# A gated cross-attention block with experts: a new attention loop, scores once, as one full fp32 matmul per 32-row tile

## The chip, the cores and the metric

One NeuronCore of a Trainium2 chip runs the whole program. The metric is the device time of one execution in microseconds, as the median of timed runs. TensorE (PE, with its weight loads listed as PEld), VectorE (DVE), ScalarE (ACT), GpSimd (POOL) and the queue of SyncE (SP) run side by side, each in the order of its own program, and wait for each other on semaphores.

## The reference

There are 64 batches of 128 tokens by 128 channels, each with a context of 77 rows by 64. Everything is fp32.

```
LN(x) = (x - mean) / sqrt(var + 1e-5)
q = LN(x) @ Wq + bq;  k = ctx @ Wk + bk;  v = ctx @ Wv + bv      # 16 heads of 8 channels
a = softmax(q_h @ k_h.T / sqrt(8))                               # per head, 128 x 77
x = x + tanh(g_xattn) * (concat_h(a @ v_h) @ Wo + bo)
gates = softmax(LN(x) @ Wg + bg); top 2 of 8 experts, weights normalised
x = x + tanh(g_ffn) * sum_e w_e * (gelu(LN(x) @ W1[e] + b1[e]) @ W2[e] + b2[e])
```

## The kernel before, in words

The program has five parts, one after another: a prologue, the attention loop, the routing, the dispatch of rows to experts, and the experts with the final sum. The change rewrites the first two; the other three keep their instructions.

**Prologue.** SP loads the context four batches at a time and x eight batches at a time. PE turns the context (L1041) and multiplies it into values (L1050), ScalarE and VectorE split every value into three bf16 parts (L610, L728 to L732), and the parts of all 64 batches lie in one big buffer, `vparts`, that shares its memory with the later expert weights (`arena`, L106 to L109). VectorE takes the statistics of all of x (L758). SP then writes zeros over the 9.3 MB table `routed` in memory, and after that two more DMAs write one 4-byte spare row number into each of its rows (L378 to L384). Behind these on the same queue stand the loads of each batch's value parts, `v_now` (L389).

**Attention loop.** `steps` (L295) runs one step for each of the 64 batches, two to a turn of the hardware loop, with ten steps before and after written out. In step k the engines work on several batches at once, so that each batch passes through some nine steps. For one batch:

- PE makes keys and queries three times over, for a high, a low and a third part (L1135, L1172: full fp32 matmuls of 96 weight columns), and ScalarE, VectorE and GpSimd form the parts (L652, L658, L818, L528). GpSimd spreads the keys of 4 heads into a block form, `km`, with a mask (L548).
- PE makes the scores of 4 heads at once with queries as rows (L1093, fp32r, 308 columns); VectorE takes the maxima (L789). These scores only serve the maxima.
- PE makes the scores again, head by head and turned, so that context rows are partitions (`scores_t`, L1080), and subtracts the maxima by a second matmul (L1082).
- ScalarE takes the exponentials twice, to fp32 and to fp16 (L639), and VectorE subtracts the fp16 part to get a second fp16 part (L781).
- PE multiplies both parts with the three value parts (`weighted`, L1111, L1113, 16 + 16 small matmuls), VectorE adds the three sums (L809), divides (L833, L840); PE turns the result and projects it (L1124, L1131).
- The second layer norm and the gate's logits follow (L859, L798, L505 to L517, L665, L1166, L1160, L829).

What sets the order is each engine's program order as written in `step`, and the semaphore waits inside it. For instance, `scores` waits for the maxima of the group before, since one PSUM bank holds one group:

```
at(pe, max_done, 4 * b + g)
nc.tensor.matmul(s_ps[:, 0:GW], qst[:, v, g, :], ...)
```

**After the loop.** VectorE finds the top two experts (from L875), PE counts (L1188, L1189), VectorE and GpSimd write each row to its experts' places (L946 to L950, L564), and the experts run 72 tiles of 256 rows (L1196 to L1220, L708, L1002, L576).

Of the kernel before, what the change touches and what calls it, by code (L numbers as in the profile page):

```python
# [7 lines left out]
F16 = mybir.dt.float16  # L24
# [9 lines left out]
GH = 4  # L34
TERMS = 3
ROWS = TERMS * GH * DK
VW = 27
# [8 lines left out]
def flamingo(nc, x, ctx_in, g_xattn, g_ffn, Wq, bq, Wk, bk, Wv, bv, Wo, bo, Wg, bg, W1, b1, W2, b2, out):  # L46
    B, T, D = x.shape
    KV, DC = ctx_in.shape[1:]
    NG = HEADS // GH
    CB = 4  # L50
    LOADS = 8
    XB = B // LOADS
    GW = GH * KV
    HALF = HEADS // 2
    SCALE = float(1.0 / (DK ** 0.5))
# [9 lines left out]
    O_GATE = HEADS * VW  # L65
# [3 lines left out]
    BUNDLE = O_B2 + D  # L69

    es = ExitStack()
    with es:
# [3 lines left out]
        expert_out = nc.dram_tensor("expert_out", (2 * B * T + TILES * TILE, D), F32, kind="Internal").ap()  # L76
# [23 lines left out]
        mean = sb("mean", [T, B, 2])  # L100
        rstd = sb("rstd", [T, B])
        shift = sb("shift", [T, B])
        half_power = sb("half_power", [T, B])
        early_ctx = sb("early_ctx", [128, B * KV])
        ctxT = early_ctx[:, :]
        arena = sb("arena", [128, max(B * HEADS * VW // 2, E * (BUNDLE + F))])  # L106
        vparts = arena[0:KV, 0:B * HEADS * VW // 2].bitcast(BF16).rearrange("p (b c) -> p b c", b=B)
# [4 lines left out]
        ctxT_now = sb("ctxT_now", [128, 2, CB * KV])  # L112
        v_rest = sb("v_rest", [KV, 2, CB * D])
        stats = sb("stats", [T, 6])
        moments = sb("moments", [T, 2, 2])

        xn = sb("xn", [T, 2, D])
        xnT = sb("xnT", [D, 2, T])
        xn2 = sb("xn2", [T, 2, D])
        v_now = sb("v_now", [KV, 2, HEADS * VW], BF16)  # L120
        xn2T = sb("xn2T", [D, 2, T])
        norm_consts = sb("norm_consts", [T, 2])
        norm2_tmp = sb("norm2_tmp", [T, 2])
        kst = sb("kst", [ROWS, 2, NG, KV], F32R)
        km = sb("km", [128, 2, NG, GH, KV], F32R)
        qb = sb("qb", [ROWS, NG, T])
        qst = sb("qst", [128, 2, NG, T], F32R)
        mx = sb("mx", [T, 2, HEADS], F32R)
        early_p = sb("early_p", [128, 2 * HEADS * T])
        p32 = early_p[0:KV, :].rearrange("p (u h q) -> p u h q", u=2, q=T)  # L130
        p1 = sb("p1", [KV, 2, HEADS, T], F16)
        p2 = sb("p2", [KV, 2, HEADS, T], F16)
        osum = sb("osum", [T, 2, HEADS, DK + 1])
        rden = sb("rden", [T, 2, HEADS])
        cc = sb("cc", [T, 2, D])
        ccT = sb("ccT", [D, 2, T])
# [15 lines left out]
        row_stats = scan[:, 0, :, 0:6]  # L152
# [12 lines left out]
        zeros = sb("zeros", [128, SUB * (D + 1)])  # L165
        spare_row = sb("spare_row", [128, TILES, SUB], I32)
# [15 lines left out]
        wbuf = part(early_ctx, 0, 2, BUNDLE)  # L182
        hT = part(early_ctx, 2 * BUNDLE, 2, FC, TILE)
        nrow = part(early_ctx, 0, ROWS_DEEP, 2, D + 1)

        early_km = km[:, :, :, :, :].rearrange("p u g h k -> p (u g h k)")
        early_qst = qst[:, :, :, :].rearrange("p u g t -> p (u g t)")
        w1_now = part(early_km, 0, 2, F)
        w1_low_now = part(early_km, 2 * F, 2, F)
        xgT = part(early_qst, 0, 2, TILE)  # L190
        xgT_low = part(early_qst, 2 * TILE, 2, TILE)
        yb = part(early_p, 4 * TILE, 2, SUB, D)
        xg = part(early_p, 6 * TILE, 2, SUB, D + 1)
        picked = part(early_ctx, 0, PICKS, RB, 2 * D)

# [1055 lines left out]
```

## Time and profile before

| | us |
|---|---|
| median of 3 timed runs (1162.77 to 1164.50) | 1163.92 |
| span of the profiled execution (its own time: the page gives no other) | 1206.5 |
| PE busy in it | 788.5 |
| VectorE busy | 865.6 |
| ScalarE busy | 570.3 |
| GpSimd busy | 712.0 |

The profiled execution is 42.6 us longer than the median. "Busy" is the time in which an engine has any instruction running; a line such as L781 names the line of the kernel that issued an instruction. The duration of one matmul includes its way through the array, so that matmuls that follow each other overlap in the records: the price of one in a stream is the distance between two starts. The page cuts the span into 40 slices, and its granted clock (PEclk) is a share of TensorE's full 2.4 GHz.

### The profile page before, as it was taken

The page shows a single profiled execution, that of the slowest core. Times are in us where ns is not written, and L with a number is a line of the kernel's source. Part 1 is how long each engine was busy: PE and PEld are TensorE (multiplying, and loading weights), DVE is VectorE, ACT ScalarE, POOL GpSimd, SP SyncE. Part 2 cuts the span into 40 slices and gives each one's busy share as a digit, 9 for nine tenths or more (in the row PEclk, how much of TensorE's full clock was granted, in tenths as well). Part 3 has the DMA queues.
Part 4 walks back from the last instruction along what each step waited for, and adds up shares of the span by engine and source line. Part 5 has one row for each costly group of instructions (what it writes and reads, how often), then busy time and mean ns, then how long its engine had stood idle before and what let it go on. Part 6 is the DMA issues. An engine that isn't in the chain of part 4 may idle for free.

```text
span 1206.5 us, 28014 instructions
## 1 busy us (share of the span) xinstructions
PE 788.5 (65%) x8178; PEld 716.5 (59%) x8178; DVE 865.6 (72%) x2094; ACT 570.3 (47%) x1120; POOL 712.0 (59%) x819
## 2 busy tenths in 40 slices
PE   3761898888888888888888200000059999999940
PEld 3651787878777777777776100000059999999930
DVE  4951999999999999999998641222246666666648
ACT  3441677776767776767675200000035554555510
POOL 8160677777777777777775156667635555555530
PEclk9665989898989999999997555555569999999975
DMA  4699000000000000000000711111112222222249
GB/s 106 182 226 9 8 11 7 7 9 7 9 7 9 7 9 7 7 9 7 9 7 8 227 36 47 46 46 53 42 47 70 74 72 69 68 73 70 70 130 316
DMA packets 97985, 66.89 MB, mean 55 GB/s; under 512 B 38186, under 2 KB 91563, under 8 KB 97963
## 3 DMA queue, kind: packets, MB, share of 16 engines
q1 hardware_dynamic: 79946, 44.37, 16.8%
q0 software_dynamic: 8704, 17.91, 4.5%
q10 hardware_dynamic: 9312, 4.34, 1.2%
q8 instruction: 11, 0.18, 0.1%
q14 instruction: 12, 0.09, 0.0%
HBM read 30.66 MB, written 31.67 MB: 52 GB/s over the span
## 4 chain that ended last, share of the span: by engine, by line
DVE 31%; issue 25%; PE 24%; DMA 7%; DVEq 5%; POOL 4%; SPq 2%; ACT 1%; POOLq 0%; ACTq 0%
PE pair_ps L1220 11%; DVE p L781 8%; DVE mx L789 5%; DMA routed<-zeros 3%; DVE cc L840 3%; PE st_ps L1209 3%; PE st_ps L1211 2%; DVE qb L850 2%; PE st_ps L1210 2%; POOL routed L564 2%; DVE kst L818 2%; PE misc_ps L1196 2%; DMA v_now<-arena 2%; DVE xs L1028 2%; DMA routed<-early_ctx,slot_now 1%
## 5 line engine op out<-in xcount | busy, mean ns | idle before, releaser
L781 DVE TENSOR_TENSOR p<-early_p,p 77x512 f16<-77x512 f32 x256 | 255.7, 1018 | 1.9
L548 POOL TENSOR_TENSOR km<-kst,headmask 96x616 fp32r<-96x616 f32 x128 | 180.4, 1428 | 103.7 <-DVE kst L818 75.0
L576 POOL DMA_INDIRECT expert_out<-early_p,row_now x144 | 142.3, 988 | 137.5 <-DVE early_p L1002 90.2
L564 POOL DMA_INDIRECT routed<-early_ctx,slot_now x128 | 126.5, 988 | 85.4 <-issue 42.6
L1080 PE MATMUL st_ps<-qst,km 128*77 128x128 f32 x1024 | 175.6, 250 | 0.9 <-DVE mx L789 0.9
L1082 PE MATMUL st_ps<-neg_ident,mx 128*77 128x128 f32 x1024 | 173.8, 249 | 0.0
L1196 PE MATMUL misc_ps<-ident,early_p 128*128 128x128 f32 x144 | 30.2, 292 | 208.2 <-DMA early_p<-routed 200.2
L1080 PEld LDWEIGHTS st_ps<-qst,km 128*77 128x77 f32 x1024 | 163.4, 167 | 1.3 <-DVE mx L789 1.3
L1082 PEld LDWEIGHTS st_ps<-neg_ident,mx 128*77 128x77 f32 x1024 | 162.3, 166 | 0.1
L699 ACT ACTIVATE qst<-misc_ps 128x256 fp32r<-128x256 f32 x72 | 27.9, 387 | 258.2 <-PE misc_ps L1196 252.5
L1093 PE MATMUL pair_ps<-km,qst 128*128 128x308 f32 x256 | 105.8, 413 | 62.3 <-DVE mx L789 60.6
L1196 PEld LDWEIGHTS misc_ps<-ident,early_p 128*128 128x128 f32 x144 | 16.6, 144 | 216.1 <-issue 212.9
L708 ACT ACTIVATE early_ctx<-st_ps,early_ctx 128x256 f32<-128x256 f32 x288 | 113.3, 479 | 64.5 <-remote 22.7
L1220 PE MATMUL pair_ps<-early_ctx 128*128 128x128 f32 x1152 | 140.9, 276 | 3.2 <-ACT early_ctx L708 3.2
L789 DVE TENSOR_REDUCE mx<-pair_ps 128x4 fp32r<-128x308 f32 x256 | 115.7, 452 | 34.6 <-PE pair_ps L1093 32.0
L1220 PEld LDWEIGHTS pair_ps<-early_ctx 128*128 128x128 f32 x1152 | 134.8, 192 | 4.7 <-ACT early_ctx L708 4.6
L639 ACT ACTIVATE p<-st_ps 77x1024 f16<-77x1024 f32 x128 | 128.9, 1007 | 0.0
L639 ACT ACTIVATE early_p<-st_ps 77x1024 f32<-77x1024 f32 x128 | 123.5, 1006 | 6.6 <-PE st_ps L1082 5.6
L946 DVE TENSOR_SCALAR early_ctx<-xs,rstd,shift 128x256 f32 (+1 forms) x64 | 27.2, 425 | 113.1 <-DMA routed<-early_ctx,slot_now 66.5
L1093 PEld LDWEIGHTS pair_ps<-km,qst 128*128 128x128 f32 x256 | 50.9, 199 | 89.9 <-DVE mx L789 82.6
L1111 PE MATMUL av_ps<-v_now,p 77*128 77x27 bf16 x1024 | 69.5, 177 | 41.9 <-DMA v_now<-arena 26.0
L528 POOL TENSOR_TENSOR qst<-qb,qst 32x512 fp32r<-32x512 f32 x64 | 81.7, 1277 | 21.6 <-ACT qst L652 13.8
(158 smaller groups left out, 2062.7 us busy)
## 6 DMA issues: line engine op xcount, KB each, us to landing
routed<-zeros SPq DMA_DIRECT2D x1, 9288.0 KB, 36.8
early_p<-routed SPq DMA_DIRECT2D x72, 129.0 KB
early_ctx<-expert_out SPq DMA_DIRECT2D x16, 512.0 KB, 6.0
v_now<-arena SPq DMA_DIRECT2D x64, 65.0 KB
xs<-in_x SPq DMA_DIRECT2D x8, 512.0 KB, 3.9
arena<-in_L_ffn_W SPq DMA_DIRECT2D x2, 2048.0 KB, 11.3
out_x<-xs ACTq DMA_DIRECT2D x16, 256.0 KB, 6.1
expert_out<-early_p,row_now POOLq DMA_INDIRECT x144
```

The costliest lines, as they stand in the source:

```text
L528: nc.gpsimd.tensor_tensor(rows, qb[32:64, :, :], rows.bitcast(F32), ALU.subtract).then_inc(q_done, 1)
L548: nc.gpsimd.tensor_tensor(km[0:ROWS, u, gs], kst[:, u, gs].bitcast(F32).unsqueeze(2).broadcast_to([ROWS, NG // 2, GH, KV]), headmask[:, :] ...
L564: nc.gpsimd.indirect_dma_start(out=routed, out_offset=bass.IndirectOffsetOnAxis(ap=slot_now[:, u, c:c + 1], axis=0), in_=nrow[:, u, c, :], ...
L576: nc.gpsimd.indirect_dma_start(out=expert_out, out_offset=bass.IndirectOffsetOnAxis(ap=row_now[:, u, s_:s_ + 1], axis=0), in_=yb[:, u, s_, ...
L639: nc.scalar.activation(dst[:, v, half * HALF:(half + 1) * HALF, :], st_ps[0:KV, half, :, :].rearrange("p a (h q) -> p (a h) q", q=T), ACT. ...
L708: nc.scalar.activation(hT[:, v, c, :], st_ps[:, v, c // 2, (c % 2) * TILE:(c % 2 + 1) * TILE], ACT.Gelu_apprx_tanh, bias=wbuf[:, v, O_B1 + ...
L781: nc.vector.tensor_tensor(p2[:, v, hs, :], p32[:, v, hs, :], p1[:, v, hs, :], ALU.subtract).then_inc(p2_done, 1)
L789: nc.vector.tensor_reduce(mx[:, 1 - u, g * GH:(g + 1) * GH], s_ps[:, 0:GW].rearrange("p (h k) -> p h k", h=GH), AX.X, ALU.max).then_inc(ma ...
L1080: nc.tensor.matmul(dst, km[:, u, h // GH, h % GH, :], qst[:, u, h // GH, :], start=True, stop=False)
L1082: last = nc.tensor.matmul(dst, mx[:, u, h:h + 1].broadcast_to([T, KV]), neg_ident[:, :], start=False, stop=True)
L1093: nc.tensor.matmul(s_ps[:, 0:GW], qst[:, v, g, :], km[:, v, g].rearrange("p h k -> p (h k)"), start=True, stop=True).then_inc(s_done, 1)
L1220: last = nc.tensor.matmul(pair_ps[:, u, s_ * D:(s_ + 1) * D], hT[:, u, c, s_ * 128:(s_ + 1) * 128], wbuf[:, u, O_W2 + c * D:O_W2 + (c + 1) ...
```

## The change

The attention part is rewritten, most of the prologue moves into its loop, and the experts' part only gets buffers of its own. What the new kernel does for one batch:

- **Queries and keys once.** `qst` and `km` are fp32 without parts. One matmul makes the queries of a batch (128 weight columns, 128 columns), one makes the keys of four batches (308 columns).
- **Scores once, as one full fp32 matmul per 32-row tile.** Heads 4t to 4t+3 have their 32 channels on partitions 32t to 32t+31. Each of four matmuls uses only those 32 rows and gives the scores of four heads (4 x 78 columns) in a PSUM bank of its own.
- **Maxima subtracted in place.** VectorE takes the maxima of 8 heads at a time from two banks; PE adds `-max` to the same banks (fp32r, 312 columns each). ScalarE takes the exponential once, to fp32, 8 heads at a time.
- **Weights turned on PE.** The exponentials of 8 heads are turned by five transposes (two heads' first 64 context rows in each of four, and the last 13 rows of all 8 heads in the fifth). ScalarE copies three of them out of PSUM, VectorE two.
- **Block-diagonal values.** Each turned chunk meets a block-diagonal value matrix of 18 columns, and the rest one of 72 columns: 5 full fp32 matmuls for 8 heads.
- **Both layer norms in one chain.** The statistics of batch k+1's first norm and of batch k-4's second norm go through VectorE and GpSimd together. One shared set of turns, copies and projections serves queries, output and gate.
- **Context work spread.** Every four steps handle the next four batches' context, one phase a step: turn, keys, paired values, rest values.
- **Clearing and loads.** `routed` is cleared by two DMAs on ScalarE's queue at step 6 that carry the spare row numbers with them; the one-number-per-row DMAs are gone, and so are `vparts` and the `v_now` loads. The small weights are loaded from ScalarE's queue. The expert weights, whose memory is no longer shared, do not wait for the loop's end.
- **The loop** has 4 steps ahead for the first context, then 8 steps to a turn of the hardware loop.

The new PE step, which sets the order of work there. b is the batch; the old `scores`, `scores_t` and `weighted` are removed. Left out in the last part are the bodies of three blocks: under `has_quad`, the phase of the context (4 transposes, or 1 matmul of `wk` with 308 columns, or 4 matmuls of `ctx_pairs` with `wv`, or 4 of `ctx_rest` with `wv`); after `weighted(0)`, one transpose each of `xn` for the queries, `cc` for the output and `xn` for the gate; after `weighted(1)`, one matmul each with `wq`, `wo` and `wg`, which wait for ScalarE's copy `tT` of the turned three.

```diff
-                def scores_t(half):
-                        nc.tensor.matmul(dst, km[:, u, h // GH, h % GH, :], qst[:, u, h // GH, :],
-                                         start=True, stop=False)
...
+                def scores(x):
+                    b = k - 1
+                    v = (u - 1) % 2
+                    if x == 0:
+                        pe.wait_ge(qh_done, b + 1)
+                        pe.wait_ge(km_done, b + 1)
+                    at(pe, exp_done, 2 * b + (x - 1))
+                    for t in range(2 * x, 2 * x + 2):
+                        rows = slice(32 * t, 32 * t + 32)
+                        last = nc.tensor.matmul(s_ps[:, t, 0:CH * LK], qst[rows, v, :],
+                                                km[rows, v].rearrange("p r k -> p (r k)"), start=True, stop=True)
+                    last.then_inc(s_done, 1)
+                def less_maxima(x):
+                    b = k - 1
+                    pe.wait_ge(max_done, 2 * b + (x + 1))
...
+                    for t in range(2):
+                        last = nc.tensor.matmul(
+                            s_ps[:, 2 * x + t, 0:CH * LK], neg_ident[:, :],
+                            mx[:, x, t * CH:(t + 1) * CH].unsqueeze(2).broadcast_to([T, CH, LK]),
+                            start=False, stop=True, skip_group_check=True)
+                    last.then_inc(less_done, 1)
+                def turn_weights(b, x):
+                    pe.wait_ge(exp_done, 2 * b + (x + 1))
+                    at(pe, ptA_sb, 2 * b + x)
+                    for c in range(3):
+                        last = nc.tensor.transpose(pair_ps[:, 0, c * T:(c + 1) * T], p[:, x, c * T:(c + 1) * T],
+                                                   ident[:, :])
+                    last.then_inc(ptA_ps, 1)
+                    at(pe, ptB_sb, 2 * b + x)
+                    nc.tensor.transpose(pair_ps[:, 1, 0:T], p[:, x, 3 * T:4 * T], ident[:, :])
+                    nc.tensor.transpose(pair_ps[0:RR, 1, T:2 * T], p[:, x, 4 * T:4 * T + RR], ident[:, :]).then_inc(ptB_ps, 1)
+                def weighted(x):
+                    b = k - 2
...
+                    pe.wait_ge(ptA_sb, 2 * b + (x + 1))
+                    pe.wait_ge(ptB_sb, 2 * b + (x + 1))
+                    base = x * HALF * VC
+                    nc.tensor.matmul(av_ps[:, base:base + HALF * VC], pt[0:RR, x, 4 * T:5 * T], v_rest[:, buf, j, x, :],
+                                     start=True, stop=True)
+                    for c in range(CH):
+                        last = nc.tensor.matmul(av_ps[:, base + c * 2 * VC:base + (c + 1) * 2 * VC],
+                                                pt[:, x, c * T:(c + 1) * T], v_pairs[:, buf, j, x * CH + c, :],
+                                                start=False, stop=True, skip_group_check=True)
+                    last.then_inc(av_done, 1)
...
+                if has(k, 1):
+                    scores(0)
+                if has_quad(k):
...
+                if has(k, 2):
+                    turn_weights(k - 2, 1)
+                    weighted(0)
...
+                if has(k, 1):
+                    less_maxima(0)
+                    scores(1)
+                if has(k, 2):
+                    weighted(1)
...
+                if has(k, 1):
+                    less_maxima(1)
+                    turn_weights(k - 1, 0)
```

ScalarE and GpSimd. ScalarE's order in a step is: the context's copy, `turned(k-2, 1)`, the copy `tT`, `exponentials(0)`, the queries' copy with bias, `exponentials(1)`, `turned(k-1, 0)`. GpSimd's is: the power for `rstd`, `km` with the head mask (128 x 308), `scaled` (128 x 256), `xn` (128 x 256), and `xs + bo_rows` (128 x 128).

```diff
+                def exponentials(x):
+                    b = k - 1
+                    act.wait_ge(less_done, 2 * b + (x + 1))
+                    at(act, ptB_ps, 2 * b + (x - 1))
...
+                    nc.scalar.activation(p[:, x, 0:HALF * HI].rearrange("q (t r k) -> q t r k", t=2, k=HI),
+                                         scores[:, :, :, 0:HI], ACT.Exp, scale=SCALE)
+                    nc.scalar.activation(p[:, x, HALF * HI:HALF * KV].rearrange("q (t r k) -> q t r k", t=2, k=RK),
+                                         scores[:, :, :, HI:KV], ACT.Exp, scale=SCALE).then_inc(exp_done, 1)
+                def turned(b, x):
+                    act.wait_ge(ptA_ps, 2 * b + (x + 1))
+                    at(act, av_done, 2 * b + (x - 1))
+                    nc.scalar.activation(pt[:, x, 0:3 * T], pair_ps[:, 0, 0:3 * T], ACT.Copy).then_inc(ptA_sb, 1)
...
+                    if k == 6:
+                        act.wait_ge(const_made, ALL_CONSTS)
+                        for v in range(2):
+                            act.dma_start(routed.rearrange("(i u p s) d -> u p i (s d)", u=2, p=128, s=SUB)[v],
...
+                    nc.gpsimd.tensor_tensor(rstd[:, k + 1, :], var_eps[:, :], half_power[:, :],
+                                            ALU.pow).then_inc(rstd_done, 1)
...
```

VectorE. Its order in a step is: the maxima for x = 0, the context's copy (64 or 104 x 512, in two of four steps), the copy of turned weights for the batch before, two bn_aggr, `var_eps`, the maxima for x = 1, `shift`, the reciprocal and `cc` from `av_ps`, `xs`, the logits, two bn_stats, the copy of turned weights for this batch's x = 0, and in one step of four two copies of 65 x 512 and 65 x 416.

```diff
-                    nc.vector.tensor_tensor(p2[:, v, hs, :], p32[:, v, hs, :], p1[:, v, hs, :],
-                                            ALU.subtract).then_inc(p2_done, 1)
...
+                    nc.vector.tensor_reduce(
+                        mx[:, x, :],
+                        s_ps[:, 2 * x:2 * x + 2, 0:CH * LK].rearrange("q t (r k) -> q t r k", k=LK)[:, :, :, 0:KV],
+                        AX.X, ALU.max).then_inc(max_done, 1)
...
+                    nc.vector.tensor_copy(pt[:, x, 3 * T:5 * T], pair_ps[:, 1, 0:2 * T]).then_inc(ptB_sb, 1)
...
```

## Rows read from the trace of the kernel before

**Rows 1.** Stages: us, five engines' busy us and counts, PEclk, DMA share, GB/s.

```profile
0.00:66.50 66.50, 35.48 (x200) 32.13 (x200) 47.22 (x123) 23.11 (x53) 37.81 (x35) 0.75 0.59 154
66.50:97.00 30.50, 19.96 (x135) 16.82 (x135) 14.61 (x24) 14.49 (x25) 15.72 (x14) 0.72 1.08 174
97.00:118.60 21.60, 1.11 (x33) 1.11 (x34) 0.00 (x0) 0.00 (x0) 0.00 (x0) 0.50 1.46 9
118.60:673.80 555.20, 470.81 (x5649) 414.96 (x5649) 530.55 (x1066) 387.99 (x679) 389.62 (x499) 0.93 0.04 13
```

**Rows 2.** Timeline of VectorE at the end of the attention loop.

```profile
673.58 0.17 DVE L829 TENSOR_TENSOR logits<-av_ps,bg_rows 128x8 f32<-128x8 f32 x1 [1.61 <-PE av_ps L1160]
```

**Rows 3.** Timeline of PE, same matmul one step apart: start, us, line, [idle<-releaser].

```profile
402.63 0.41 PE L1093 MATMUL pair_ps<-km,qst 128*128 128x308 f32 x1 [0.86 <-DVE mx L789]
...
411.40 0.41 PE L1093 MATMUL pair_ps<-km,qst 128*128 128x308 f32 x1 [0.86 <-DVE mx L789]
```

**Rows 4.** Groups by line, VectorE: busy, mean ns | idle before, releaser.

```profile
L781 DVE TENSOR_TENSOR p<-early_p,p 77x512 f16<-77x512 f32 x256 | 255.7, 1018 | 1.9
...
L789 DVE TENSOR_REDUCE mx<-pair_ps 128x4 fp32r<-128x308 f32 x256 | 115.7, 452 | 34.6 <-PE pair_ps L1093 32.0
...
L1002 DVE TENSOR_TENSOR early_p<-pair_ps,early_ctx 128x256 f32<-128x256 f32 x72 | 30.6, 424 | 55.8 <-PE pair_ps L1220 54.4 <-issue 0.8
...
L803 DVE TENSOR_TENSOR xs<-pair_ps,xs 128x128 f32 x54 | 15.7, 291 | 3.2
...
L891 DVE TENSOR_REDUCE row_stat<-onehot 128x64 f32<-128x512 f32 x2 | 1.4, 686 | 0.1
```

**Rows 5.** Waits: who waited for whom, us, times, longest.

```profile
PE pair_ps L1093 <- DVE mx L789: 60.6, 96, 0.9
```

**Rows 6.** Timeline of SP's queue before the loop.

```profile
87.40 9.52 SPq L383 DMA_DIRECT2D routed<-spare_row  x2
96.97 22.48 SPq L389 DMA_DIRECT2D v_now<-arena  x3
```

**Rows 7.** Timeline in the loop: weight loads and matmuls of one form.

```profile
403.01 0.96 PEld L1172 LDWEIGHTS misc_ps<-xnT,wq 128*96 128x96 f32 x8
...
406.95 0.75 PEld L1135 LDWEIGHTS misc_ps<-early_ctx,wk 128*96 128x96 f32 x8 [0.24 <-issue]
...
409.05 0.40 PE L1093 MATMUL pair_ps<-km,qst 128*128 128x308 f32 x1
...
409.29 0.22 PE L1080 MATMUL st_ps<-qst,km 128*77 128x128 f32 x1
```

**Rows 8.** Timeline in the expert tiles: weight loads.

```profile
951.31 0.25 PEld L1196 LDWEIGHTS misc_ps<-ident,early_p 128*128 128x128 f32 x2
...
951.89 0.19 PEld L1209 LDWEIGHTS st_ps<-qst,km 128*128 128x128 f32 x1
...
952.01 0.19 PEld L1210 LDWEIGHTS st_ps<-qst,km 128*128 128x128 f32 x1
```

**Rows 9.** Chain of waits, longest pieces: start, us, what.

```profile
50.60 36.78 DMA routed<-zeros
...
953.24 1.78 PE pair_ps L1220 x16
```

**Rows 10.** Groups by line, ScalarE and GpSimd.

```profile
L548 POOL TENSOR_TENSOR km<-kst,headmask 96x616 fp32r<-96x616 f32 x128 | 180.4, 1428 | 103.7 <-DVE kst L818 75.0 <-PE st_ps L1082 28.7
...
L639 ACT ACTIVATE p<-st_ps 77x1024 f16<-77x1024 f32 x128 | 128.9, 1007 | 0.0
...
L708 ACT ACTIVATE early_ctx<-st_ps,early_ctx 128x256 f32<-128x256 f32 x288 | 113.3, 479 | 64.5 <-remote 22.7 <-DVE early_ctx L1010 20.0 <-PE st_ps L1211 19.4
...
L509 POOL TENSOR_TENSOR rstd<-norm_tmp,half_power 128x1 f32 x54 | 30.0, 555 | 13.6 <-POOL norm_tmp L505 13.6
```

**Rows 11.** Timeline of ScalarE at the start.

```profile
3.19 0.45 ACTq L587 DMA_DIRECT2D gate<-in_g_ffn  x1
...
3.67 1.28 ACT L589 ACT_TABLE_LOAD   x1 [3.67 <-issue]
```

More of the change, by code:

```diff
@@ L99, in flamingo @@
         xs = sb("xs", [T, B, D])
[L100 to L107, printed above, removed]
+        arena = sb("arena", [128, E * (BUNDLE + F)])
         experts = arena[:, 0:E * BUNDLE].rearrange("p (e c) -> p e c", e=E)
@@ L358, in _ @@
+            load_ctx(0, 0)
             load_x(0)
-            for t in range(TERMS):
-                sp.dma_start(wq3[:, :, 32 * t:32 * t + 32],
-                             Wq.rearrange("d (g i) -> d g i", g=NG)).then_inc(weights_in, 16)
-                sp.dma_start(wk3[0:DC, :, 32 * t:32 * t + 32],
-                             Wk.rearrange("d (g i) -> d g i", g=NG)).then_inc(weights_in, 16)
-                with nc.allow_non_contiguous_dma("one bias row per partition"):
-                    sp.dma_start(bq3[32 * t:32 * t + 32, :],
-                                 bq.rearrange("(g i) -> i g", g=NG)).then_inc(weights_in, 16)
+            load_ctx(1, 1)
@@ L377, in _ @@
-            sp.wait_ge(const_made, ALL_CONSTS)
-            sp.dma_start(routed.rearrange("(i p s) d -> p i (s d)", p=128, s=SUB),
-                         zeros[:, :].unsqueeze(1).broadcast_to([128, TILES, SUB * (D + 1)])).then_inc(cleared, 16)
-            sp.wait_ge(cleared, 16)
-            with nc.allow_non_contiguous_dma("one number per row"):
-                for s_ in range(SUB):
-                    sp.dma_start(routed.rearrange("(i p s) d -> p i s d", p=128, s=SUB)[:, :, s_, D],
-                                 spare_row[:, :, s_].bitcast(F32)).then_inc(cleared, 16)
@@ L581, in _ @@
         def _(act):
+            act.dma_start(wk[0:DC, :], Wk).then_inc(kv_weights_in, 16)
+            act.dma_start(wk[DC:DC + 1, :], bk.rearrange("(a n) -> a n", a=1)).then_inc(kv_weights_in, 16)
+            act.dma_start(wv[0:DC, :], Wv).then_inc(kv_weights_in, 16)
+            act.dma_start(wv[DC:DC + 1, :], bv.rearrange("(a n) -> a n", a=1)).then_inc(kv_weights_in, 16)
+            act.dma_start(wq[:, :], Wq).then_inc(q_weights_in, 16)
+            with nc.allow_non_contiguous_dma("one bias per partition"):
+                act.dma_start(bq_col[:, :], bq.rearrange("(p a) -> p a", a=1)).then_inc(q_weights_in, 16)
@@ L1033, in _ @@
         def _(pe):
-            def turn(c, u):
-                pe.wait_ge(ctx_in_u[u], (c // 2) * 16 + 16 if isinstance(c, int) else (c - u) * 8 + 16)
-                if not isinstance(c, int) or c >= 2:
-                    pe.wait_ge(ctxT_sb, 2 * c - 2)
-                dst = misc_ps if u == 0 else av_ps
-                for j in range(CB):
-                    last = nc.tensor.transpose(dst[0:DC + 1, j * KV:(j + 1) * KV], ctx_rows[:, u, j, :],
-                                               ident[0:KV, 0:KV])
-                last.then_inc(ctxT_ps, 1)
@@ L1045, in values @@
-            def values(c, u):
-                pe.wait_ge(ctxT_sb, c * 2 + 1)
-                if not isinstance(c, int) or c >= 2:
-                    pe.wait_ge(v_chain, c * 3 - 5)
-                for j in range(CB):
-                    last = nc.tensor.matmul(st_ps[0:KV, u, 0, j * D:(j + 1) * D],
-                                            ctxT_now[:, u, j * KV:(j + 1) * KV], wv[:, :], start=True, stop=True)
-                last.then_inc(v_ps, 1)
-            pe.wait_ge(const_made, VALUES_CLEAR)
```

962 lines of the change are left out of this document (428 added, 534 removed).

## The prediction

> **What bounds the kernel now.** I read the stages first: one view cuts the span into stretches and gives each engine's busy time. In the attention loop VectorE is busy 530.55 of 555.2 us, 96%, PE 85%, ScalarE and GpSimd 70% [rows 1]. The loop ends with the last logits, at 673.75 [rows 2]. The same matmul comes back after 411.40 - 402.63 = 8.77 us, so a step is 8.77 us [rows 3], and PE's largest idle time in it is put down to VectorE's maxima, 60.6 us in 96 waits [rows 5]. The groups by line say why VectorE is full: the subtraction that makes the second fp16 part costs 255.7 us, 4.0 a step [rows 4]. The stretch ahead of the loop matters as much. From 97.0 to 118.6 no engine computes (PE 1.11 us of 21.6) while the DMA engines are full and move only 9 GB/s [rows 1]: the one-number-per-row writes stand on SP's queue, and the value loads behind them are held for 22.48 us [rows 6], after 36.78 us of clearing [rows 9]. What follows 673.75 keeps its instructions; I leave its 532.7 us as they are.
>
> **What goes.** The whole stretch before the loop (two passes over x and the context, the stall) and VectorE's 4 us a step. So the question is what a step costs on each engine now, and how soon steady steps begin.
>
> **A step on VectorE, ScalarE, GpSimd.** VectorE: 512 elements take 0.686, 308 take 0.452 [rows 4], so maxima of 616 are about 0.79, twice; the turned halves of 256 about 0.42, twice; context copies of 512 in three of four steps and 416 more in one, (3 x 0.69 + 0.6) / 4 = 0.67; `xs` and `cc` 0.29 each, two bn_stats as long; and five or six operations on few columns at under 0.25, 1.1 together. Sum 1.58 + 0.84 + 0.67 + 1.16 + 1.1 = 5.4 us. ScalarE: 256 elements take 0.479, 1024 take 1.007 [rows 10], 0.69 ns an element more; so 512 are 0.65 and 104 some 0.35: exponentials 2.0, two turned copies of 384 at 0.57, `tT` 0.57, queries 0.4, context about 0.4, sum 4.5. GpSimd: 616 elements take 1.43 [rows 10], so 308 at most 0.8, 256 twice 0.7, the power about 0.56, the last sum 0.6: 3.4. All three stay below what PE needs.
>
> **A step on PE.** Full fp32 is two instructions: L1220's eight matmuls show as x16 in 1.78 us, 0.111 each [rows 9]. With 96 weight columns and 128 moving ones the pitch is (0.96 - 0.17) / 7 = 0.113 [rows 7]; with 77 moving it is (0.75 - 0.17) / 7 = 0.083, where 0.17 stands for the last load's own record (0.19 for 128 columns [rows 8]). So 128 moving columns or 128 weight columns cost 0.11, whichever is larger. 312 moving columns at 0.11 / 128 each are 0.27. A transpose is a single instruction; two of them load weights in 0.25 [rows 8], at most 0.125 each, and I take the 0.11 of the other loads of 128 columns. fp32r with 256 columns stands 0.12 apart [rows 8], so 312 are at most 0.15. Then:
> - scores: 4 matmuls, 8 instructions x 0.27 = 2.16
> - less maxima: 4 x 0.15 = 0.60
> - turned weights: 10 x 0.11 = 1.10
> - weighted values: 10 matmuls of 128 weight columns, 20 x 0.111 = 2.22
> - three turns 0.33; three projections 6 x 0.111 = 0.67
> - context, mean of four phases: (0.3 + 0.54 + 0.89 + 0.89) / 4 = 0.66
>
> Sum 7.74 us. No row shows a matmul on 32 rows, so the scores are bounded. Above: each time PE goes from 128 rows to 32 and back (four borders a step) it may lose the tail of the last matmul and the cover of a weight load. L1093's record is 0.40 and the next line starts after 0.24, so the tail is 0.16; of the 0.24 its columns need 0.15, so a bare load is 0.09 [rows 7]. That makes 0.25 a border, 1.0 a step. Below: the two matmuls of a pair use different rows and could overlap, one of four instructions each time, 2 x 0.27 = 0.54 less. I take 0.26 more, a quarter of the upper end: streams of different forms follow each other here at their own pitch, which speaks for cheap borders, and after a wait one load of 0.1 is bare. The step is 8.0 us, 0.8 less than now.
>
> The Trainium skill bears on both ends. TensorEngine Tiling (Array Packing), Key Properties, says that changing the tiling mode drains TensorE; that is the upper end, and the sum would be 8.75. TensorE: Matmul & The Clock Gate, Part 3, says that tiles in different row groups run concurrently; that is the lower end, 7.2 to 7.5. No run here shows either.
>
> **Do the waits hold PE up?** I lay one step out from scores(0) at 0, each handover at 0.2 (an estimate: a matmul's record lasts that much longer than its pitch). Scores(0) end 1.1, context 1.8, turn 2.3, weighted(0) 3.4, turns 3.8, less(0) 4.1, scores(1) 5.2, weighted(1) 6.3, projections 7.0, less(1) 7.3, turn 7.9. VectorE's maxima run 1.3 to 2.1 (wanted at 3.8) and 5.4 to 6.2 (wanted at 7.0). ScalarE's exp(0) runs 4.3 to 5.3 (wanted at 7.3), the queries' copy 7.2 to 7.6 (wanted at 8.0: the shortest slack, 0.4), exp(1) 7.6 to 8.6 and the turned copy to 9.2 (wanted at 9.4 to 9.9 in the next step). GpSimd's norm and `km` have most of a step. So nothing ends later than PE, and all other engines' work is covered; if that cover went, the queries' copy would be late first.
>
> **The ends.** ScalarE first issues twelve loads: the sixth starts at 3.19, so at 0.48 apart they end near 6.5, and 1.28 of table load follow [rows 11]. The first context copy is at about 8. Four context phases at 2 us each (matmul at half clock, handover, copy), then step 0 with one queue of turn, copy, projection, bias (3 us) and step 1, where the scores' chain is bare (6 us): steady steps start near 25, between 20 and 32. Sixty-two steps at 8.0 are 496. Four late steps lack the context, -2.6. After the last scores come one short step (6.7) and four that are chains over VectorE, GpSimd and PE, about 12 in all: 19. The last logits come at 25 + 496 - 2.6 + 19 = 537, against 673.75: 136 us earlier. The clear, moved to ScalarE's queue, is two issues of 0.45 [rows 11]; its 36.78 us lie beside steps 6 to 10, where context for four steps was loaded eight steps ahead. If that cover went, it would cost at most those 37 us. The expert loads on SP no longer wait for the loop; they were hidden by the dispatch, so nothing is gained.
>
> The profiled execution would take 1206.5 - 136 = 1070. It is 42.6 above the median of the runs; taken off, 1028, or scaled by 1163.9 / 1206.5, 1032. I say 1030.
>
> **Rivals.**
> - *Pairs overlap* (15%): a step of 7.2 to 7.46. For it: different rows, different banks. Against: no row, and the second instruction of a matmul needs the same rows as the first. 62 x 0.54 to 0.8 less: 980 to 997.
> - *Every border drains* (18%): 8.75 a step, 62 x 0.75 = 46 more: 1076.
> - *Handovers decide* (10%): PE waits some 0.5 a step for ScalarE or VectorE, above all where two wait on one another's banks. For it: slacks of 0.2 to 0.4 in a ring of four engines. Against: the walk above, and PE's only large wait now is for an engine 96% full. 31 more: 1061.
> - *The 32-row matmuls do not stream* (5%), the slower side: if each of the 8 instructions pays its weight load and record alone, 0.19 + 0.41 at least [rows 3, 7, 8], that is 4.8 and more against 2.16. From 136 / 62 = 2.2 us a step more, at 10.2, the gain is gone; at 10.7 the time is 1030 + 62 x 2.7 = 1197. Against it: a bare load stands only after waits here.
> - *The change does less than it says* is one with the last but one: VectorE's work goes, but the step stays near 8.8 because PE takes its place. Even then the 22 us stall and most of the 118 us ahead of the loop go.
>
> **How the numbers follow.** The forecast with a step of 7.7 to 8.3 and a start between 20 and 32, 1007 to 1055, holds 50%. The five cases above leave 2% for a balance near zero, half of it within 0.2% (about what a measurement of this kernel can tell from no change) and half slower. Faster 0.93, same 0.01, slower 0.06. The range 978 to 1090 takes in both bounds of the scores and the handovers, and leaves out the slower side and the best of the overlap.
>
> **What would show it.** PE over 90% busy in the loop at a granted clock near 1.0, with VectorE near 5.4 / 8.0 = 67%; a step of 8.0 between equal matmuls; the scores' instructions 0.27 apart; the last logits near 537, the first scores near 20; no stretch without compute before the loop. It is wrong if PE idles on ScalarE's or VectorE's copies, if the scores' instructions stand further apart or start in pairs, or if anything after the loop changes its length.

## The result, and the profile after

The changed kernel takes 1270.56 us (median of four: 1243.04 to 1285.43) against 1163.35 for the kernel before. It is slower: 1.0746 times as long, 95% interval 1.0687 to 1.0805. That ratio is formed from the two quicker executions of four alone; by the medians of all it is 1.092. The forecast was 1030, with a range of 978 to 1090. The profiled execution took 1285.43, its span is 1283.6.

First the page: busy time and instructions of PE and VectorE, then slices of the span for PE, VectorE and the granted clock in tenths.

```profile
PE 1014.5 (79%) x5778; PEld 872.6 (68%) x5778; DVE 574.8 (45%) x1864; ACT 370.6 (29%) x933; POOL 470.5 (37%) x626
...
PE   5979999999999999999999994000002999999950
...
DVE  3343333333333335533355335522224666666649
...
PEclk9985555555555559855598555555555999999985
```

VectorE is no longer the bound: its row holds mostly threes in the loop, where [rows 1] had 530.55 us busy of 555.2. PE is full in every slice of the loop from the fourth on. But under its nines the granted clock reads 5: half speed, 1.2 of 2.4 GHz. The stages show it in numbers (the columns are those of [rows 1]):

```profile
100.00:300.00 200.00, 200.00 (x821) 163.71 (x821) 67.85 (x219) 51.87 (x129) 44.33 (x74) 0.50 0.12 26
...
542.00:634.00 92.00, 92.00 (x381) 75.55 (x380) 31.13 (x100) 23.57 (x58) 20.71 (x35) 0.50 0.28 76
640.00:660.00 20.00, 20.00 (x155) 16.23 (x155) 12.10 (x41) 9.23 (x25) 9.02 (x15) 1.00 0.00 0
672.00:694.00 22.00, 22.00 (x172) 18.11 (x170) 13.36 (x46) 10.62 (x29) 9.39 (x16) 1.00 0.00 1
694.00:698.00 4.00, 4.00 (x25) 3.62 (x25) 2.07 (x9) 1.50 (x4) 1.64 (x3) 0.63 0.00 0
698.00:770.00 72.00, 72.00 (x297) 58.13 (x297) 24.03 (x75) 17.77 (x45) 15.49 (x27) 0.50 0.00 1
```

A step is read from one reciprocal of VectorE to the next, in the timeline (start, duration, [idle before, releaser]):

```profile
605.72 0.26 DVE L691 RECIPROCAL rden<-av_ps 128x16 f32<-128x16 f32 x1 [1.38 <-PE av_ps L980]
619.28 0.26 DVE L691 RECIPROCAL rden<-av_ps 128x16 f32<-128x16 f32 x1 [1.37 <-PE av_ps L980]
...
680.32 0.26 DVE L691 RECIPROCAL rden<-av_ps 128x16 f32<-128x16 f32 x1 [0.34 <-PE av_ps L980]
687.49 0.26 DVE L691 RECIPROCAL rden<-av_ps 128x16 f32<-128x16 f32 x1 [0.34 <-PE av_ps L980]
```

That is 13.56 at half clock and 7.17 at full, for the same phase of the context. The mean of the four phases is (12.94 + 13.56 + 14.24 + 14.20) / 4 = 13.74 at half, and (6.87 + 7.17 + 7.54 + 7.51) / 4 = 7.27 at full. Of the 63 intervals, 43 are over 12 us and take 585.2 us together; at 7.27 they would take 313. So about 272 us of the 1285 are the clock's, with the 7.3 us of the pause below among them. The last logits come at 788.20, where [rows 2] had 673.58:

```profile
788.20 0.17 DVE L709 TENSOR_TENSOR logits<-misc_ps,bg_rows 128x8 f32<-128x8 f32 x1 [2.46 <-PE misc_ps L1055]
```

At one place PE did idle. ScalarE issues the second clear of the dispatch buffer from its queue, and stands in it:

```profile
77.31 0.41 ACTq L568 DMA_DIRECT2D routed<-empty  x1
...
77.76 11.14 ACTq L568 DMA_DIRECT2D routed<-empty  x1
...
89.00 0.49 ACT L522 ACTIVATE pt<-pair_ps 128x384 f32<-128x384 f32 x1 [10.89 <-issue]
...
89.54 0.70 PE L977 MATMUL av_ps<-v_rest,pt 104*128 104x72 f32 x2 [7.34 <-ACT pt L522]
```

PE waits 7.34 us, and the clock falls for the first time in that pause (0.63 over 82 to 90, then 0.50). This gave two theories. **S**: what PE executes in the loop decides its clock. **T**: the stop decides.

### The profile page after: what moved, and what is told of

Read it like the earlier page. It is cut to its first block, busy times and chain, and to the rows that moved or that the text cites. A ratio compares the mean times of both kernels' runs of the same rounds, so it can differ in the third digit from the quotient of the medians.

```text
span 1283.6 us, 20870 instructions
## 1 busy us (share of the span) xinstructions
PE 1014.5 (79%) x5778; PEld 872.6 (68%) x5778; DVE 574.8 (45%) x1864; ACT 370.6 (29%) x933; POOL 470.5 (37%) x626
## 4 chain that ended last, share of the span: by engine, by line
PE 78%; issue 7%; POOL 6%; DVE 4%; DMA 3%; ACTq 1%; DVEq 1%; ACT 1%; POOLq 0%; SPq 0%
PE av_ps L980 14%; PE s_ps L942 11%; PE pair_ps L1103 10%; PE pair_ps L962 6%; POOL routed L466 5%; PE s_ps L952 5%; PE av_ps L977 4%; PE s_ps L1093 3%; PE s_ps L1092 3%; PE s_ps L1094 3%; PE misc_ps L1047 3%; PE misc_ps L1007 2%; PE misc_ps L1014 2%; PE misc_ps L1051 2%; PE pair_ps L967 2%
## 5 line engine op out<-in xcount | busy, mean ns | idle before, releaser
L637 DVE TENSOR_REDUCE mx<-s_ps 128x8 fp32r<-128x616 f32 x128 | 102.3, 799 | 232.1 <-PE s_ps L942 231.9
L980 PE MATMUL av_ps<-v_pairs,pt 128*128 128x18 f32 x1024 | 201.9, 339 | 0.0
L980 PEld LDWEIGHTS av_ps<-v_pairs,pt 128*128 128x128 f32 x1024 | 200.5, 290 | 0.0
L478 POOL DMA_INDIRECT expert_out<-yb,row_now x144 | 142.1, 987 | 116.7 <-DVE yb L878 92.7
L942 PE MATMUL s_ps<-km,qst 32*128 32x312 f32 x512 | 157.4, 706 | 0.5 <-ACT qst L557 0.5
L466 POOL DMA_INDIRECT routed<-nrow,slot_now x128 | 127.2, 994 | 68.4 <-issue 35.1
L1103 PE MATMUL pair_ps<-late 128*128 128x128 f32 x1152 | 140.0, 275 | 0.0
L597 ACT ACTIVATE late<-s_ps,late 128x256 f32<-128x256 f32 x288 | 113.0, 475 | 75.3 <-PE s_ps L1094 75.3
L1103 PEld LDWEIGHTS pair_ps<-late 128*128 128x128 f32 x1152 | 134.7, 192 | 0.1
L952 PE MATMUL s_ps<-mx,neg_ident 128*128 128x312 f32 x256 | 98.6, 483 | 0.2 <-DVE mx L637 0.2
```

The costliest lines, as they stand in the source:

```text
L466: nc.gpsimd.indirect_dma_start(out=routed, out_offset=bass.IndirectOffsetOnAxis(ap=slot_now[:, u, c:c + 1], axis=0), in_=nrow[:, u, c, :], ...
L478: nc.gpsimd.indirect_dma_start(out=expert_out, out_offset=bass.IndirectOffsetOnAxis(ap=row_now[:, u, s_:s_ + 1], axis=0), in_=yb[:, u, s_, ...
L597: nc.scalar.activation(hT[:, v, c, :], st_ps[:, v, c // 2, (c % 2) * TILE:(c % 2 + 1) * TILE], ACT.Gelu_apprx_tanh, bias=wbuf[:, v, O_B1 + ...
L637: nc.vector.tensor_reduce(mx[:, x, :], s_ps[:, 2 * x:2 * x + 2, 0:CH * LK].rearrange("q t (r k) -> q t r k", k=LK)[:, :, :, 0:KV], AX.X, A ...
L942: last = nc.tensor.matmul(s_ps[:, t, 0:CH * LK], qst[rows, v, :], km[rows, v].rearrange("p r k -> p (r k)"), start=True, stop=True)
L952: last = nc.tensor.matmul(s_ps[:, 2 * x + t, 0:CH * LK], neg_ident[:, :], mx[:, x, t * CH:(t + 1) * CH].unsqueeze(2).broadcast_to([T, CH, ...
```

## The experiments

All kernels are the changed kernel with the edits shown; from e2 on the clears stand on SP's queue as in e1, but for e10. "Step" is the mean over the steps from 110 to 500 us, in the first two rows the mean of the four phases at either clock, and in e6, whose loop ends at 396 us, the mean of the four phases; the clock is that of the stretches there, and where it reads 1.00 the length of the step bears it out. The expectations took 7.13 us for a step at full clock; over all four phases it is the 7.27 above.

| run | us (median) | ratio to before, 95% | step, us | clock |
|---|---|---|---|---|
| changed kernel | 1270.56 | 1.0746 (1.0687 to 1.0805) | 13.74 / 7.27 | 0.50 / 1.00 |
| e1 clears on SP | 1220.50 | unclear (1172.4 to 1274.7) | 13.74 / 7.27 | 0.50 / 1.00 |
| e2 scores on 128 rows | 1077.53 | 0.9253 (0.9222 to 0.9283) | 8.63 | 1.00 |
| e3 eight wide fillers | 1063.42 | 0.908 (0.9035 to 0.9125) | 8.13 | 1.00 |
| e4 eight narrow fillers | 1454.98 | 1.2537 (1.2451 to 1.2624) | 14.89 | 0.50 |
| e5 eight wide fillers on 32 rows | 1570.00 | 1.3494 (1.3435 to 1.3553) | 16.4 | half |
| e6 no pair matmuls | 904.19 | 0.7771 (0.773 to 0.7813) | 5.82 | 1.00 |
| e7 128 rows, copies shared | 1034.04 | 0.8891 (0.886 to 0.8921) | 7.93 | 1.00 |
| e8 four wide fillers | 1041.07 | 0.8933 (0.8894 to 0.8973) | 7.72 | 1.00 |
| e9 half the scores on 128 rows | 1042.42 | 0.8976 (0.8945 to 0.9008) | 8.15 | 0.93 to 0.97 |
| e10 as e7, clears on ScalarE | 1044.80 | 0.8999 (0.8982 to 0.9015) | 7.94 | 1.00 |
| e11 128 rows first, then four fillers | 1036.38 | 0.8937 (0.891 to 0.8963) | 7.93 | 1.00 |
| e12 128 rows first, then two | 1344.12 | unclear (1266.2 to 1371.0) | 13.9 | 0.50 |

**e1: without the stop.**

```
 block.scalar, step 6:
-    for v in range(2): act.dma_start(routed...[v], empty[:, v]...).then_inc(cleared, 16)
 block.sync, ahead of the expert loads:
+    sp.wait_ge(const_made, ALL_CONSTS)
+    for v in range(2): sp.dma_start(routed...[v], empty[:, v]...).then_inc(cleared, 16)
```

> The two clears of the dispatch buffer are issued from SP's queue, ahead of the expert loads, instead of from ScalarE's in step 6; all else is the changed kernel. Theory S (the stream): PE's granted clock falls because of what PE executes in the loop, so without ScalarE's 11 us stop it still lies at half for most of the loop, with PE 100% busy; 1230 to 1280 us, the stop itself being worth about 9. Theory T (the stop): the 7.3 us in which PE idled at 82 us made it fall, and nothing else does; then a step stays at 7.1 us, the last logits come near 24 + 62 x 7.13 + 19 = 485 instead of 788, and the time is 960 to 1000.

Its four executions took 1172.40 to 1274.72, their median 10 us below the range of S and far above that of T. In the profiled one PE's longest wait in the loop was 0.8 us, and yet (where the clock falls first, then the stretch from 300 to 500, columns as above):

```profile
100.00:102.00 2.00, 2.00 (x16) 1.41 (x16) 0.50 (x5) 1.00 (x3) 1.12 (x2) 1.00 0.04 8
102.00:104.00 2.00, 2.00 (x15) 2.00 (x16) 1.42 (x4) 0.12 (x1) 0.86 (x2) 0.77 0.00 0
104.00:106.00 2.00, 2.00 (x10) 1.74 (x9) 0.85 (x4) 1.20 (x4) 1.02 (x2) 0.50 0.00 0
...
300.00:500.00 200.00, 200.00 (x824) 163.01 (x820) 67.57 (x217) 51.80 (x128) 43.46 (x72) 0.50 0.02 7
```

So the stop isn't needed for the clock to fall. T fails; S stands, and the runs that follow change PE's stream to test it.

**e2: the scores on all rows.**

```
-qst = sb("qst", [D, 2, T])
+qst = sb("qst", [D, 2, 4, T])      # zero outside 32 rows in each of the four copies
-matmul(s_ps[:, t, 0:CH * LK], qst[rows, v, :],    km[rows, v]..., start=True, stop=True)
+matmul(s_ps[:, t, 0:CH * LK], qst[:, v, t, :],    km[:, v]...,    start=True, stop=True)
+for t in range(4): activation(qst[rows, u % 2, t, :], misc_ps[rows, 0:T], ...)   # ScalarE: four copies, was one
```

> As the run with the clears on SP, and each of the four score matmuls takes all 128 rows: the queries stand in four copies that are zero outside their 32 rows, so the results are the same. Full rows cannot overlap in pairs, 8 x 0.27 = 2.16 us a step against about 1.5 on 32 rows: 0.6 more at full clock. Theory R (rows): the 32-row matmuls are what lets the granted clock fall; it stays near 1.0 and the step is 7.7 to 7.9: 1000 to 1040 us. Theory V (the weighted values, or all the short matmuls together, hold it down): the clock stays at half for most of the loop and the step there is 13.7 + 1.2 = 14.9: 1290 to 1340.

PE now has more to do, and the kernel is faster than before. The stretch from 300 to 500 of e2, and from e2's groups the scores (busy, mean ns | idle before):

```profile
300.00:500.00 200.00, 181.41 (x1314) 160.87 (x1313) 103.31 (x344) 102.35 (x273) 70.50 (x117) 1.00 0.36 86
```

```profile
L949 PE MATMUL s_ps<-km,qst 128*128 128x312 f32 x512 | 164.0, 444 | 50.0 <-ACT qst L570 50.0
```

PE is busy 91% of the stretch, not 100%, at a clock of 1.00 instead of 0.50. The time is above my 1000 to 1040 because PE now waits 50.0 us for ScalarE's four copies of the queries, 0.8 a step; without that wait the step of 8.63 would be 7.8, as expected.

**e3, e4, e5: fillers.** Eight matmuls a step whose results nobody reads, at the same places (e3: `n` = 200 columns on 128 rows; e4: the same weights, 16 columns; e5: 200 columns, with 32 rows of the weights).

```
+def fill(bank): matmul(bank[:, 512 - n:512], neg_ident[rows, :], fill_in[rows, 0:n], start=True, stop=True)
+    fill(...)   # once in scores(x), once in turn_weights, twice in weighted(x)
```

> As the run with the clears on SP, and PE gets 8 further fp32r matmuls a step, of 200 moving columns each, whose results nobody reads: one ahead of each pair of scores, one in each turning of weights, two ahead of each half of the weighted values. At 0.15 us for 312 columns that is 8 x 0.096 = 0.8 us a step at full clock, 1.6 at half. Theory C (what PE executes holds the clock down, too little of it being the streaming of moving columns): the granted clock rises near 1.0, the step is 7.9: 1010 to 1050 us, faster for more work. If the clock is set by something else (the stop, the time, the chip), it stays at half and the step is 15.3: 1300 to 1380.

> The control of the run with wide fillers: the same 8 further matmuls a step at the same places with the same weights, of 16 moving columns each instead of 200. Theory C: no help, the clock lies at half as often as before, and the time is that of the run with the clears on SP plus 64 x 8 x 0.05 to 0.2 us, so 1250 to 1380. If the number of matmuls or of weight loads is what counts, it rises as with the wide ones: 1010 to 1050.

> As the run with wide fillers (8 a step, 200 moving columns), but each filler stands on 32 rows of weights and of moving data instead of 128. Theory R (rows: a matmul on 32 rows does little to keep the clock up, which is why the 32-row scores let it fall): the granted clock lies at half for most of the loop, the step is 13.7 + 1.6 = 15.3: 1310 to 1400 us. Theory C' (it is the time spent on moving columns, on however many rows): the clock stays up as with the 128-row fillers: 1045 to 1100.

The stretch from 300 to 500 in e3, then in e4:

```profile
300.00:500.00 200.00, 200.00 (x1594) 172.30 (x1595) 111.49 (x370) 80.30 (x217) 75.27 (x125) 1.00 0.31 76
```

```profile
300.00:500.00 200.00, 200.00 (x872) 174.95 (x872) 63.27 (x204) 47.52 (x118) 40.71 (x68) 0.50 0.02 6
```

PE is 100% busy in both. Against e1, which has the clears at the same place, the fillers of 200 columns make the kernel 157 us faster, those of 16 columns 234 slower, and no execution of e1 lies among theirs. All three came out above their ranges. In e3 the first five steps still run at half clock (13.8 to 15.8 us each, to 116 us), and the step is then 8.1, not 7.9. In e4 the clock falls after the first steps and does not come back in the loop, where it did in e1. In e5 the clock's column shows 1.00 to the end: no change was recorded in the loop, because it never rose. Its steps say so, 58 in a row from the first one on at 15.0 to 16.9 us, and so do the pair matmuls (groups by line, first e5, then e4, then e7, where the clock is 1.00):

```profile
L994 PE MATMUL av_ps<-v_pairs,pt 128*128 128x18 f32 x1024 | 233.7, 373 | 0.0
```

```profile
L994 PE MATMUL av_ps<-v_pairs,pt 128*128 128x18 f32 x1024 | 229.3, 368 | 0.0
```

```profile
L1000 PE MATMUL av_ps<-v_pairs,pt 128*128 128x18 f32 x1024 | 129.5, 260 | 0.0
```

373 ns is the duration at half clock. With the same fillers on 32 rows the clock not only stayed low, it never rose in the loop. So of the three fillers only those of 200 columns on 128 rows held it. What in e5 made the difference is not shown further: on 32 rows the fillers also add changes between 128 and 32 rows to each step, and no run separates the two.

**e6: the short matmuls out.**

```
 weighted(x):  matmul(av_ps[...72 columns], pt[0:RR, x, ...], v_rest[...], start=True, stop=True)
-    for c in range(CH): matmul(av_ps[...18 columns], pt[:, x, ...], v_pairs[...], start=False, stop=True)
```

> As the run with the clears on SP, but the eight pair matmuls of the weighted values (128 weight columns, 18 moving ones, 16 instructions a step) are left out; only the values of the keys from 64 on are summed, so the attention's result is another. Theory C (all that PE executes counts: short moving streams behind full weight loads pull the clock down as the 32-row scores do): the granted clock stays near 1.0; PE has 7.1 - 16 x 0.11 = 5.4 us a step, as VectorE, so a step takes 5.6 to 6.4: 24 + 62 x 6 + 19 + 495 = 910, 880 to 940 us. Theory R alone (the 32-row scores are the cause, whatever else runs): it stays at half, step 13.7 - 16 x 0.22 = 10.2: 1130 to 1200.

```profile
100.00:300.00 200.00, 197.99 (x1395) 151.07 (x1394) 154.35 (x516) 114.14 (x300) 103.53 (x173) 1.00 0.05 14
```

That is the stretch from 100 to 300. The 32-row scores are all still there, with their four changes of rows a step, and the clock is up. So they alone aren't the cause. In this stream taking out either the 32-row scores (e2) or the matmuls of 18 columns behind full weight loads (e6) is enough, and so is adding wide ones (e3).

**e7: the fastest version.** As e2, but ScalarE makes two of the four copies and VectorE two:

```
 ScalarE: for t in range(2): activation(qst[rows, u % 2, t, :], misc_ps[rows, 0:T], Identity, bias=bq_col[rows])
+VectorE: for t in range(2, 4): tensor_scalar(qst[rows, u % 2, t, :], misc_ps[rows, 0:T], bq_col[rows], None, add)
```

> The scores on 128 rows with zero-padded queries again; of the four query copies of a step ScalarE makes two and VectorE two, instead of all four on ScalarE, where PE waited 50.0 us for them in the loop, 0.8 a step. If that wait goes, the step falls from 8.2 to 7.4 to 7.6 at a granted clock near 1.0: 1030 to 1050 us, the fastest so far. If another handover takes its place (VectorE's later copies, the keys on GpSimd): 1060 to 1080. If the clock needed PE's short pauses to be what they are, it falls to half for part of the loop: over 1100.

1034.04, within the range, though the step of 7.93 is not the 7.4 to 7.6 expected; PE's idle time ahead of the scores fell from 50.0 to 8.1 us, and PE is busy 98% of the loop at a clock of 1.00. It is 11% faster than before, and close to what had been forecast for the change itself.

**e8, e11, e12: how little will do.** e8 is e3 with only the four fillers of `weighted`. e11 is e7, but takes 128 rows only for k < 8 and then 32 rows with four fillers; e12 has two.

```
 e8:   -fill() in scores(x) and in turn_weights
 e11:  +rows = slice(0, 128) if isinstance(k, int) and k < 8 else slice(32 * t, 32 * t + 32)
       fill() twice in each weighted(x), from k = 8 on
 e12:  fill() once in each weighted(x)
```

> As the run with wide fillers, but only the four ahead of the weighted values are kept; those at the scores and at the turned weights are gone. If four a step are enough, the clock stays near 1.0 and the step is 7.1 + 0.4 = 7.5: 1063 - 63 x 0.4 = 1038, 1025 to 1050 us. If it takes more, the clock falls for part of the loop, in other places from run to run: 1080 to 1250.

> A version to beat the others: the clears on SP; in the first twelve steps, ahead of the loop proper, the scores stand on 128 rows (with them the clock rose at 29 us, with the four fillers alone only near 100); from then on they stand on 32 rows, and four wide fillers a step precede the weighted values. Theory C: the granted clock is up from about 29 us and stays; steps of 7.27 + 0.45 = 7.72 against 7.93 with full rows throughout: 1034 - 55 x 0.21 = 1022, 1015 to 1030 us. If the four fillers are just too few, the clock falls in places, other ones in each run: 1035 to 1150.

> The same with two wide fillers a step instead of four, one ahead of each half of the weighted values. If two hold the clock up, steps are 7.27 + 0.22 = 7.5: 1034 - 55 x 0.43 = 1010, 1003 to 1018 us. If what a step holds of full-row streaming is now too little, the clock falls and comes back at other places in each run, as without fillers but less often: 1040 to 1200, with a wide spread.

e8 came out at 1041, as expected, and e11 at 1036, above its 1015 to 1030: its steps are 7.93, not e8's 7.72 (the stretch from 110 to 300, first e8, then e11):

```profile
110.00:300.00 190.00, 190.00 (x1492) 159.55 (x1491) 109.38 (x368) 79.66 (x214) 74.29 (x123) 1.00 0.05 14
```

```profile
110.00:300.00 190.00, 186.54 (x1450) 155.62 (x1452) 122.99 (x406) 87.89 (x233) 72.16 (x120) 1.00 0.04 11
```

PE idles 3.46 of 190 us in e11 and not at all in e8, 0.14 of the 0.21 a step; the rest stays open. Fillers on 32-row scores gained nothing over e7. e12 missed both of its ranges: with two fillers the clock, up since the start, falls after 100 us with PE 99.7% busy and doesn't come back in the loop (stretches of e12):

```profile
60.00:100.00 40.00, 39.53 (x299) 33.46 (x297) 26.65 (x88) 19.64 (x53) 15.78 (x27) 1.00 0.06 16
100.00:200.00 100.00, 99.73 (x489) 82.77 (x487) 45.21 (x145) 31.31 (x80) 24.04 (x40) 0.60 0.03 8
200.00:300.00 100.00, 100.00 (x415) 82.44 (x415) 37.30 (x120) 27.46 (x69) 22.07 (x37) 0.50 0.03 7
```

Three of its four executions took longer than the longest of e1, which has no fillers. So two fillers did not do half of what four did, and the runs give no simple measure of how much is enough.

**e9: half the scores on 128 rows.** As e7, with this edit:

```
-matmul(s_ps[:, t, ...], qst[:, v, t, :], km[:, v]...)
+rows = slice(0, 128) if x == 0 else slice(32 * t, 32 * t + 32)
+matmul(s_ps[:, t, ...], qst[rows, v, t, :], km[rows, v]...)
```

> The scores on 128 rows with the query copies shared by ScalarE and VectorE (step 7.93 us at full clock), but only the first pair of score matmuls of a step takes 128 rows; the second pair stands on 32 rows again. Theory C (what PE executes in the loop, rows and columns together, decides the clock): if half the scores on full rows are enough, the granted clock stays near 1.0 and the step is 7.93 - 0.33 = 7.6: 1034 - 63 x 0.33 = 1013, 1005 to 1022 us. If not, the clock lies at half for parts of the loop: 1060 to 1250. If only the time PE spends counted and not the rows, nothing would be lost by it either way, so a fall of the clock here speaks for the rows.

1042, between the two expectations: the clock falls again and again, each time for a few microseconds (the page of e9, tenths per slice):

```profile
PEclk9999899998999899989985555555699999999965
```

Steps without a fall take 7.45 to 8.08, those with one up to 10.8. So with half the scores on full rows the clock is down for part of the time, where it was up throughout with all of them (e7).

**e10: the stop again, at a stream that holds the clock.** As e7, with the clears back on ScalarE's queue.

> The scores on 128 rows with shared query copies, and the two clears of the dispatch buffer are back on ScalarE's queue in step 6, as in the changed kernel. Theory S (the stream decides, a stop of PE costs its own length): ScalarE stands about 11 us at the second issue, PE idles some 7 to 9 us for it, the granted clock falls at most for a few us and comes back: 1034 + 7 to 14 = 1040 to 1050. Theory T (a stop of that length puts the clock to half and it stays there): the loop goes on at half, 14 us a step and more: over 1200.

```profile
70.00:75.00 5.00, 2.38 (x16) 1.74 (x15) 1.48 (x6) 0.00 (x0) 2.70 (x5) 1.00 1.09 270
75.00:80.00 5.00, 0.00 (x0) 0.00 (x0) 0.00 (x0) 0.47 (x2) 0.30 (x1) 0.60 1.09 305
80.00:85.00 5.00, 4.93 (x22) 4.90 (x23) 1.80 (x8) 2.31 (x8) 0.00 (x0) 0.50 1.11 210
85.00:90.00 5.00, 5.00 (x34) 4.28 (x33) 2.14 (x8) 2.18 (x7) 1.02 (x2) 0.88 1.10 292
```

The clock falls in the pause and is back within 10 us; 1044.80 - 1034.04 = 10.8 us. So the stop costs its own length (PE waits 7.69 us) and a few microseconds at half clock. T fails here too.

## Why the prediction was wrong, point by point

- **The step that failed** is the one by which PE's durations were taken for the new loop: "PE over 90% busy in the loop at a granted clock near 1.0". The sum used prices from stretches at or near full clock and took the clock as given, with no bound on the other side and no rival that touched it. PE was 100% busy at half clock; 43 steps of 13.6 instead of 7.27 us are 272 us. Without them the profiled execution would have taken about 1285 - 272 = 1013. [rows 1] could have warned: the clock stood at 0.93 in the old loop while PE was 85% busy. I quoted the 85% and not the 0.93. The slower side, at 6%, had one rival, 32-row matmuls that do not stream; they streamed well, and the loss came from elsewhere.
- **A step on PE**, at full clock, was to be 7.74 + 0.26 = 8.0 and was 7.27. The rival *pairs overlap* (7.2 to 7.46) was right. The pitch shows it, first the changed kernel's 32-row scores, then e7's on 128 rows (start of the four instructions, start of the next line):

```profile
688.96 0.80 PE L942 MATMUL s_ps<-km,qst 32*128 32x312 f32 x4
689.68 1.16 PE L1007 MATMUL misc_ps<-wv,ctx_pairs 65*128 65x128 f32 x8
```

```profile
30.04 1.24 PE L962 MATMUL s_ps<-km,qst 128*128 128x312 f32 x4
31.12 1.06 PE L1027 MATMUL misc_ps<-wv,ctx_pairs 65*128 65x128 f32 x8
```

  0.72 against 1.08, which is the 4 x 0.27 of the sum. The pairs save 0.36 each, so two a step give 7.74 - 0.72 = 7.02, and 7.27 leaves 0.25. That this equals the 0.26 taken for the borders may be chance: it is a remainder that holds every error of the sum, and no run measures a border by itself.
- **VectorE, ScalarE, GpSimd**: off the path, as said. At full clock their busy time over 672 to 694 is 13.36, 10.62 and 9.39 of 22, so 4.4, 3.5 and 3.1 us a step; I had 5.4, 4.5 and 3.4, a little too much.
- **Handovers**: PE is 100% busy at full clock, so none held it up. In e2 the queries' copy was late first, as the walk had named it.
- **The ends**: first scores near 20, measured 20.8. But PE then ran at half clock until about 55 (a step of 13.14 from 40.0 on), where I had steady steps at 25. In e7, with full rows, the matmuls reach their full-clock pitch at about 29.
- **The clear** was to lie beside steps 6 to 10. Its transfer did; its issue did not. "Two issues of 0.45" were 0.41 and 11.14, and what stood behind the second was ScalarE's turned copy, which PE waits for. Where the clock holds, that costs 10.8 us (e10 against e7), inside the bound of 37.
- **After the loop**: 1283.6 - 788.4 = 495 against 532.7 in the old profile. e2, e3 and e7 have 494 to 496 as well. I had noted that the old execution lay 42.6 above the median and took that off; a difference of 38 lies here, 16 of it ahead of the first expert tile (old kernel, then changed kernel):

```profile
887.07 0.66 PE L1196 MATMUL misc_ps<-ident,early_p 128*128 128x128 f32 x2 [199.39 <-DMA early_p<-routed]
```

```profile
985.87 0.66 PE L1079 MATMUL misc_ps<-ident,xg 128*128 128x128 f32 x2 [183.57 <-DMA xg<-routed]
```

  Whether that is the delay of the one old execution profiled or comes with the experts' new buffers is not shown; in the second case the prediction, which left this part as it was and named a change of its length as a sign of being wrong, was right here by luck.
- Where the clock is at 1.00 from 29 us on, the change is worth what was forecast: e7, with a step 0.66 us longer than the changed kernel's at full clock, takes 1034. That its step of 7.93 is so near the 8.0 is partly luck: its scores have neither the borders nor the overlap that the sum weighed. It doesn't save the prediction: the kernel as changed does not keep the clock.

## What to carry to other kernels

Before a new PE stream is priced, ask what clock it will be granted: a row "PE 100% busy" says nothing of it, and a stream of 32-row matmuls and of few columns behind full weight loads was run here at half speed. Read the clock beside the busy share, and price the new loop at both levels. If it falls, more work can be the cure: zero-padding the operand to all 128 rows, with its copies shared, cost 0.66 us a step at full clock, and each step that had run at half clock became 5.8 us shorter (13.74 to 7.93).

## What the runs showed of the hardware that was not expected

- The clock fell and stayed at half with PE 100% busy (changed kernel, e1, e4, e12). The Trainium skill, TensorE: Matmul & The Clock Gate, "HAM oscillation — how this bites in real kernels", names PE's idle gaps as what lets it fall. e10 agrees that a pause does; the other runs show that a PE without recorded gaps is not enough (200.00 of 200.00 us at 0.50 in e1). Here the measurement decides.
- Zeros did not stand in the way: in e2 and e7 each score matmul holds zeros in 96 of its 128 rows of weights, and the clock stayed at 1.00.
- Two fp32 matmuls on different 32-row groups took 0.72 us instead of 1.08. The Trainium skill, TensorE: Matmul & The Clock Gate, Part 3, says that such tiles run concurrently; the trace agrees in kind.
- Of two equal DMA issues of 4644 KB each on one queue the first took 0.41 us, the second 11.14.

What stays open: what in PE's work the chip counts, whether the 32 rows or the changes between 32 and 128 rows make the difference, why two wide fillers (e12) did worse than none (e1), and why the clock falls at other steps in each execution of the changed kernel and of e1 (1172 to 1275 for one program).
